# Zeroing of pT on GpSimd, preparation steps placed anew, and new orders on all engines

## The diff under test

All four engines get a new ORDER. The preparation steps stand elsewhere among the first images' phases, the steady part repeats with another interleaving, and the PSUM banks are given anew. GpSimd has a fourth preparation step, the zeroing of pT's last 32 partitions, which VectorE did in its last one; ScalarE waits for it ahead of the first image's exponentials. A tile idle_x is zeroed on VectorE and TensorE waits for it at its start; the idle products that would use it have counts of 0 everywhere, so none is issued.

```diff
 ORDER = {
     "pe": """
-tok@0 x1T@7 qk1@0 s1@67 s1@45 qk1@3 v1@2 tok@1 s1@67 qk1@0 s1@34 s1@12 s1@56 x1T@0 ctx@7 qk1@0 ctx@4 ctx@3 s1@56 s1@12 qk1@0
...
+tok@0 x1T@1 qk1@0 qk1@7 qk1@6 s1@45 s1@23 v1@1 tok@0 s1@67 s1@45 x1T@0 s1@12 s1@67 ctx@3 qk1@0 qk1@4 ctx@5 ctx@1 qk1@2 s1@67
...
# the steady part, one image (before) and one of two images that alternate (after)
-s1@67 s1@01 x1T@2 gT@3 ms@4 sm@5 sm sm ms ms ctx@2 o2@6 o2@7 rstd@5 rstd@6 qk1@3 rstd@4 gb@7 gb@5 ctx@0 ctx@1 o2@4 rstd@7
-gb@0 v2@6 s1@45 s1@23 qk1@1 wo@0 v1@6 v2@7 v2@1 tok@0 v2@7 rstd@6 s1@45 s2@23 qk1@7 rstd@1 proj@0 x2T@1 s2@67 s2@23 s2@45
-qk@1 qk@0 s1@67 s2@12 s2@34 qk@0 qk@5 qk@1 nmT@0 qk@2 st@01 st@34 st@67 st@01 st@23 st@45
+qk@6 st@45 st@23 st@01 st@45 st@23 st@01 s1@67 s1@45 ms@2 ms ms ctx@3 sm@0 sm sm qk1@1 gT@2 rstd@6 o2@7 o2@4 rstd@0 qk1@2
+rstd@7 gb@6 gb@0 rstd@5 o2@4 ctx@7 ctx@6 gb@4 rstd@0 v2@1 qk1@5 s1@23 s1@67 v2@4 wo@0 v1@1 tok@4 v2@0 rstd@7 s2@56 s2@34
+s1@12 proj@0 s2@56 s2@34 v2@7 x2T@2 s1@01 s2@56 s2@34 qk@7
...
     "dve": """
-fold tok prep prep prep x1T prep prep prep qk1 prep fold s1 s1 qk1 tok s1 qk1 s1 ctx s1 s1 x1T ctx ctx qk1 cl cl fold cl s1
...
-rstd rstd rstd s2 proj s2 s2 s2 s2 s2 nm nmT gl gate gate gate gs on on on proj
+prep fold prep prep tok prep prep prep x1T fold prep qk1 qk1 s1 s1 qk1 tok s1 s1 ctx ctx x1T s1 s1 fold ctx qk1 cl qk1 cl cl
...
# the last image's gate and variance steps on VectorE
-gate gate gate gs var rstd rstd on rstd on on rstd rstd rstd s2 proj
+gate gate gate var rstd gs rstd rstd on on rstd on rstd rstd s2 s2 proj
...
# the last image's products on TensorE
-gT@7 ms@6 sm@0 sm sm ms ms o2@1 o2@0 rstd@7 rstd@6 rstd@5 gb@4
+ms@3 ms ms sm@2 sm sm gT@0 rstd@1 o2@7 o2@1 rstd@0 rstd@7 gb@6
     "act": """
-prep nx1 x1T prep qk1 prep prep prep qk1 prep s1 s1 v1 qk1 s1 nx1 s1 x1T s1 s1 ctx qk1 ctx ctx qk1 s1 s1 v1 nx2 qk1 s1 x2T
+prep prep nx1 prep x1T prep qk1 prep qk1 prep qk1 s1 s1 v1 s1 nx1 s1 x1T s1 s1 qk1 ctx qk1 ctx ctx qk1 s1 s1 v1 nx2 s1 x2T
     "pool": """
-root1 nx1l h1b prep root1 prep nx1l prep h1b root2 nx2l root1 sq sq nx1l sq sq sq sq h2b bias bias bl bias bias h1b root2 bl
+root1 nx1l prep h1b prep root1 nx1l prep prep h1b root2 nx2l root1 h2b nx1l sq sq sq sq sq sq bias bias bl bl bias bias bias
...
-"prep": range(0, 3)
+"prep": range(0, 4)
...
+                if n == 3:
+                    pool.wait_ge(s_const, QK_READY)
+                    nc.gpsimd.memset(pT[96:128], 0.0).then_inc(s_values, 1)
+                    pool.wait_ge(s_values, PADDED2)
...
+            pe.wait_ge(s_idle, 1)
+            idle_products(banks[:, 7, :], IDLE_FIRST)
...
             def exp2(img, t):
                 if img == 0:
                     act.wait_ge(s_const, ROWS_READY)
+                    act.wait_ge(s_values, PADDED2)
...
+            V.memset(idle_x[:], 0.0).then_inc(s_idle, 1)
...
-                    V.memset(pT[96:128], 0.0)
```

More of the change, by code:

```diff
@@ L43 @@
 TOKENS_READY, LAYER1_READY, QK_READY, ROWS_READY = 1, 2, 3, 4
-VALUES_READY, OUTPUT_READY = 1, 2
+VALUES_READY, OUTPUT_READY, PADDED2 = 1, 2, 3
 HIGH_LAYER1, HIGH_VALUES, HIGH_OUTPUT = 4, 7, 9
@@ L50 @@
 SUM_SCALE = 4096.0
+IDLE_FIRST = 0
+IDLE_BEFORE = {"tok": 0, "x1T": 0, "qk1": 0, "s1": 0, "ctx": 0}
 PAD_SCORE = -1e30
@@ new lines @@
+ms ms ctx@3 sm@0 sm sm qk1@1 gT@2 rstd@6 o2@7 o2@4 rstd@0 qk1@2 rstd@7 gb@6 gb@0 rstd@5 o2@4 ctx@7 ctx@6 gb@4 rstd@0 v2@1
+qk1@5 s1@23 s1@67 v2@4 wo@0 v1@1 tok@4 v2@0 rstd@7 s2@56 s2@34 s1@12 proj@0 s2@56 s2@34 v2@7 x2T@2 s1@01 s2@56 s2@34 qk@7
+qk@2 qk@5 x1T@6 qk@3 nmT@4 qk@7 qk@5 st@01 st@23 st@45 st@01 st@23 st@45 s1@67 s1@01 ms@2 ms ms ctx@3 sm@4 sm sm qk1@5 gT@2
+rstd@6 o2@7 o2@6 rstd@7 qk1@4 rstd@6 gb@0 gb@7 rstd@1 o2@2 ctx@6 ctx@0 gb@7 rstd@5 v2@2 qk1@1 s1@34 s1@67 v2@0 wo@5 v1@2
+tok@0 v2@1 rstd@0 s2@67 s2@45 s1@23 proj@1 s2@67 s2@45 v2@0 x2T@3 s1@12 s2@67 s2@45 qk@0 qk@3 qk@6 x1T@7 qk@4 nmT@5 qk@0
@@ new lines @@
+x2T@3 s1@12 s2@67 s2@45 qk@0 qk@3 qk@6 x1T@7 qk@4 nmT@5 qk@0 qk@6 st@45 st@23 st@01 st@45 st@23 st@01 s1@67 s1@45 ms@2 ms ms
+ctx@3 sm@0 sm sm qk1@1 gT@2 rstd@6 o2@7 o2@4 rstd@0 qk1@2 rstd@7 gb@6 gb@0 rstd@5 o2@4 ctx@7 ctx@6 gb@4 rstd@0 v2@1 qk1@5
+s1@23 s1@67 v2@4 wo@0 v1@1 tok@4 v2@0 rstd@7 s2@56 s2@34 s1@12 proj@0 s2@56 s2@34 v2@7 x2T@2 s1@01 s2@56 s2@34 qk@7 qk@2
+qk@5 x1T@6 qk@3 nmT@4 qk@7 qk@5 st@01 st@23 st@45 st@01 st@23 st@45 s1@67 s1@01 ms@2 ms ms ctx@3 sm@4 sm sm qk1@5 gT@2
+rstd@6 o2@7 o2@6 rstd@7 qk1@4 rstd@6 gb@0 gb@7 rstd@1 o2@2 ctx@6 ctx@0 gb@7 rstd@5 v2@2 qk1@1 s1@34 s1@67 v2@0 wo@5 v1@2
@@ new lines @@
+tok@0 v2@1 rstd@0 s2@67 s2@45 s1@23 proj@1 s2@67 s2@45 v2@0 x2T@3 s1@12 s2@67 s2@45 qk@0 qk@3 qk@6 x1T@7 qk@4 nmT@5 qk@0
+qk@6 st@45 st@23 st@01 st@45 st@23 st@01 s1@67 s1@45 ms@2 ms ms ctx@3 sm@0 sm sm qk1@1 gT@2 rstd@6 o2@7 o2@4 rstd@0 qk1@2
+rstd@7 gb@6 gb@0 rstd@5 o2@4 ctx@7 ctx@6 gb@4 rstd@0 v2@1 qk1@5 s1@23 s1@67 v2@4 wo@0 v1@1 tok@4 v2@0 rstd@7 s2@56 s2@34
+s1@12 proj@0 s2@56 s2@34 v2@7 x2T@2 s1@01 s2@56 s2@34 qk@7 qk@2 qk@5 x1T@6 qk@3 nmT@4 qk@7 qk@5 st@01 st@23 st@45 st@01
+st@23 st@45 s1@67 s1@01 ms@2 ms ms ctx@3 sm@4 sm sm qk1@5 gT@2 rstd@6 o2@7 o2@6 rstd@7 qk1@4 rstd@6 gb@0 gb@7 rstd@1 o2@2
@@ new lines @@
+ctx@6 ctx@0 gb@7 rstd@5 v2@2 qk1@1 s1@34 s1@67 v2@0 wo@5 v1@2 tok@0 v2@1 rstd@0 s2@67 s2@45 s1@23 proj@1 s2@67 s2@45 v2@0
+x2T@3 s1@12 s2@67 s2@45 qk@0 qk@3 qk@6 x1T@7 qk@4 nmT@5 qk@0 qk@6 st@45 st@23 st@01 st@45 st@23 st@01 s1@67 s1@45 ms@2 ms ms
+ctx@3 sm@0 sm sm qk1@1 gT@2 rstd@6 o2@7 o2@4 rstd@0 qk1@2 rstd@7 gb@6 gb@0 rstd@5 o2@4 ctx@7 ctx@6 gb@4 rstd@0 v2@1 qk1@5
+s1@23 s1@67 v2@4 wo@0 v1@1 tok@4 v2@0 rstd@7 s2@56 s2@34 s1@12 proj@0 s2@56 s2@34 v2@7 x2T@2 s1@01 s2@56 s2@34 qk@7 qk@2
+qk@5 x1T@6 qk@3 nmT@4 qk@7 qk@5 st@01 st@23 st@45 st@01 st@23 st@45 s1@67 s1@01 ms@2 ms ms ctx@3 sm@4 sm sm qk1@5 gT@2
@@ new lines @@
+st@23 st@45 s1@67 s1@01 ms@2 ms ms ctx@3 sm@4 sm sm qk1@5 gT@2 rstd@6 o2@7 o2@6 rstd@7 qk1@4 rstd@6 gb@0 gb@7 rstd@1 o2@2
+ctx@6 ctx@0 gb@7 rstd@5 v2@2 qk1@1 s1@34 s1@67 v2@0 wo@5 v1@2 tok@0 v2@1 rstd@0 s2@67 s2@45 s1@23 proj@1 s2@67 s2@45 v2@0
+x2T@3 s1@12 s2@67 s2@45 qk@0 qk@3 qk@6 x1T@7 qk@4 nmT@5 qk@0 qk@6 st@45 st@23 st@01 st@45 st@23 st@01 s1@67 s1@45 ms@2 ms ms
+ctx@3 sm@0 sm sm qk1@1 gT@2 rstd@6 o2@7 o2@4 rstd@0 qk1@2 rstd@7 gb@6 gb@0 rstd@5 o2@4 ctx@7 ctx@6 gb@4 rstd@0 v2@1 qk1@5
+s1@23 s1@67 v2@4 wo@0 v1@1 v2@4 rstd@5 s2@23 s2@67 s1@01 proj@4 s2@23 s2@56 v2@7 x2T@4 s1@01 s2@23 s2@56 qk@7 qk@4 qk@2 qk@3
@@ new lines @@
+nmT@0 qk@1 qk@7 st@56 st@34 st@12 st@56 st@34 st@01 s1@56 s1@23 ms@7 ms ms ctx@4 sm@0 sm sm gT@1 rstd@7 o2@5 o2@6 rstd@7
+rstd@5 gb@3 gb@2 rstd@6 o2@0 ctx@1 ctx@7 gb@5 rstd@3 v2@2 v2@6 wo@7 v2@0 rstd@1 s2@23 s2@45 proj@0 s2@67 s2@12 v2@3 x2T@0
+s2@12 s2@67 qk@0 qk@5 qk@4 qk@3 nmT@2 qk@1 qk@0 st@67 st@45 st@23 st@01 st@67 st@45 ms@3 ms ms sm@2 sm sm gT@0 rstd@1 o2@7
+o2@1 rstd@0 rstd@7 gb@6 gb@5 rstd@4 o2@3 gb@2 rstd@1 v2@0 v2@7 v2@6 rstd@5 s2@34 s2@12 proj@0 s2@67 s2@45 v2@3 s2@67 s2@12
+nmT@0 st@67 st@45 st@23 st@01 st@67 st@45 sm@3 sm sm gT@2 o2@0 o2@1 gb@0 gb@7 o2@6 gb@7 proj@0
@@ L205 @@
[L205 to L209, removed]
@@ L215 @@
-s2 x2T proj s2 s2 s2 s1 s2 s2 nm nmT gl gate ctx gate gate s1 s1 x1T ctx gs var ctx rstd rstd on rstd qk1 on cl cl fold cl
-on s1 rstd s1 qk1 wo tok s1 rstd rstd qk1 s2 x2T proj s2 s2 s2 s1 s2 s2 nm nmT gl gate ctx gate gate s1 s1 x1T ctx gs var
-ctx rstd rstd on rstd qk1 on cl cl fold cl on s1 rstd s1 qk1 wo tok s1 rstd rstd qk1 s2 x2T proj s2 s2 s2 s1 s2 s2 nm nmT gl
-gate ctx gate gate s1 s1 x1T ctx gs var ctx rstd rstd on rstd qk1 on cl cl fold cl on s1 rstd s1 qk1 wo tok s1 rstd rstd qk1
-s2 x2T proj s2 s2 s2 s1 s2 s2 nm nmT gl gate ctx gate gate s1 s1 x1T ctx gs var ctx rstd rstd on rstd qk1 on cl cl cl on s1
@@ L220 @@
-rstd s1 qk1 wo s1 rstd rstd qk1 s2 x2T proj s2 s2 s2 s1 s2 s2 nm nmT gl gate ctx gate gate s1 s1 ctx gs var ctx rstd rstd on
-rstd on cl cl cl on rstd wo rstd rstd s2 x2T proj s2 s2 s2 s2 s2 nm nmT gl gate gate gate gs var rstd rstd on rstd on on
-rstd rstd rstd s2 proj s2 s2 s2 s2 s2 nm nmT gl gate gate gate gs on on on proj
+prep fold prep prep tok prep prep prep x1T fold prep qk1 qk1 s1 s1 qk1 tok s1 s1 ctx ctx x1T s1 s1 fold ctx qk1 cl qk1 cl cl
+s1 s1 qk1 wo tok s1 x2T s1 ctx ctx x1T s1 s1 fold var rstd rstd rstd ctx qk1 rstd cl qk1 cl cl rstd s1 s1 qk1 wo tok rstd s1
@@ new lines @@
+s2 s2 s2 s2 x2T s1 s2 s2 nm gl ctx nmT gate ctx gate x1T gate s1 s1 fold var rstd gs rstd rstd ctx on on qk1 rstd cl qk1 cl
+cl on rstd s1 s1 qk1 wo tok rstd s1 s2 s2 proj s2 s2 x2T s1 s2 s2 nm gl ctx nmT gate ctx gate x1T gate s1 s1 fold var rstd
+gs rstd rstd ctx on on qk1 rstd cl qk1 cl cl on rstd s1 s1 qk1 wo tok rstd s1 s2 s2 proj s2 s2 x2T s1 s2 s2 nm gl ctx nmT
+gate ctx gate x1T gate s1 s1 fold var rstd gs rstd rstd ctx on on qk1 rstd cl qk1 cl cl on rstd s1 s1 qk1 wo tok rstd s1 s2
+s2 proj s2 s2 x2T s1 s2 s2 nm gl ctx nmT gate ctx gate x1T gate s1 s1 fold var rstd gs rstd rstd ctx on on qk1 rstd cl qk1
@@ new lines @@
```

(67 more changed lines are left out.)

86 lines of the change are left out of this document (23 added, 63 removed).

## The program it belongs to

```python
h = tok(x)                                   # 197 tokens x 192
# attention 1, on layernorm(h)
scores = einsum('bhqe,bhke->bhqk', q, k) * scale
probs = softmax(scores, axis=2)              # over the queries
h = h + (probs @ v) @ Wo + bo
# attention 2, on x = layernorm(h)
q, k = layernorm(q) * w + b, layernorm(k) * w + b      # per head, width 64
attn = softmax(q * 64**-0.5 @ k.T)
o = attn @ v
gates = ...                                  # 2 shared heads, and the best 2 of 10 routed heads
h = h + (gates[..., None] * o) @ proj_w + proj_b
```

## Baseline

| | before |
|---|---|
| median of 3 executions | 756.04 us (755.83 to 757.22) |
| profiled execution | 755.51 us, span 753.7 us on its slowest core |
| spans of the 8 cores | 752.1 to 753.7 us |
| mean granted TensorE clock, cores 0 to 3 / 4 to 7 | 0.976 / 0.961 |
| TensorE busy | 694.4 us (92%) |
| VectorE, ScalarE, GpSimd busy | 570.3, 550.4, 417.4 us (76%, 73%, 55%) |

### Its profile

One profiled execution on the slowest core, in us unless ns is written; L12 is line 12 of the kernel. 1 busy time (PEld: TensorE's weight loads), 2 busy tenths in 40 slices (PEclk: granted clock), 3 DMA queues, 4 the chain that ended last, 5 costly groups with the idle time before them and its releaser, 6 DMA issues.

```text
span 753.7 us, 25054 instructions; the slowest of 8 cores (752.1 to 753.7 us)
## 1 busy us (share of the span) xinstructions
PE 694.4 (92%) x9720; PEld 587.6 (78%) x9720; DVE 570.3 (76%) x1644; ACT 550.4 (73%) x1621; POOL 417.4 (55%) x544
## 2 busy tenths in 40 slices
PE   4338788999999999999999999999999999999986
...
DVE  3685577888778787978877787879788777887562
ACT  1277777778787778878787877788787878875542
POOL 4413356574747656555737476565657374748451
PEclk9995899999999999999999999999999999999999
...
## 3 DMA queue, kind: packets, MB, share of 16 engines
...
## 4 chain that ended last, share of the span: by engine, by line
PE 76%; ACT 9%; DVE 6%; POOL 5%; issue 3%; DMA 1%; SPq 0%; POOLq 0%; ACTq 0%; DVEq 0%
PE banks L686 73%; ACT p L1032 3%; ACT parts L988 2%; ACT xn L988 2%; PE banks L723 2%; POOL qkb L663 2%; POOL qkn L658 1%; POOL parts L619 1%; POOL rstd L603 1%; ACT qkc L1044 1%; DMA ident<-in_ident 1%; POOL oT L677 1%; DVE pT L1188 1%; PE banks L861 0%; DVE nmax L1239 0%
## 5 line engine op out<-in xcount | busy, mean ns | idle before, releaser
L1032 ACT ACTIVATE p<-banks,nmax 99x197 f32<-99x197 f32 x384 | 157.0, 434 | 2.3 <-DVE nmax L1239 2.2
L658 POOL TENSOR_TENSOR qkn<-qkn,ln_b 128x396 f32<-128x396 f32 x96 | 88.8, 939 | 94.7 <-DVE qkn L1332 94.7
L686 PE MATMUL banks<-qkb 64*99 64x197 f16 x2304 | 128.9, 249 | 2.8 <-POOL qkb L663 2.2
L1239 DVE TENSOR_REDUCE nmax<-banks 99x4 f32<-99x788 f32 x96 | 92.1, 976 | 41.3 <-PE banks L686 41.3
L686 PEld LDWEIGHTS banks<-qkb 64*99 64x99 f16 x2304 | 106.6, 123 | 12.3 <-issue 5.3
L663 POOL TENSOR_TENSOR qkb<-qkn,qkb 128x396 f16<-128x396 f32 x96 | 89.8, 945 | 10.2 <-ACT qkb L1052 10.0
L686 PE MATMUL banks<-x2T,wqkc 128*128 128x198 f16 (+1 forms) x960 | 92.8, 251 | 1.9 <-DVE x2T L1275 1.1
L1338 DVE TENSOR_REDUCE nmax<-banks 99x4 f32<-99x788 f32 x96 | 89.3, 971 | 0.8 <-PE banks L686 0.6
L686 PEld LDWEIGHTS banks<-x2T,wqkc 128*128 128x128 f16 (+1 forms) x960 | 82.0, 98 | 6.9 <-issue 1.3
L1032 ACT ACTIVATION_READ_ACCUMULATOR p<-banks,nmax 99x1 f32 x384 | 83.1, 217 | 0.0
L652 POOL TENSOR_TENSOR sq<-qkc 128x396 f32<-128x396 f32 x96 | 78.6, 847 | 5.2 <-ACT qkc L1044 5.2
...
## 6 DMA issues: line engine op xcount, KB each, us to landing
...
```

The costliest lines, as they stand in the source:

```text
L658: nc.gpsimd.tensor_tensor(normed, normed, ln_b[:].unsqueeze(2).to_broadcast([128, 2, TP]), op=ALU.add).then_inc(s_qkb.up(), 1)
L686: return nc.tensor.matmul(o, l, r, start=first, stop=last)
L1032: last = nc.scalar.activation(p1[0:TC, h, c, :], o[0:TC, j, c * T:c * T + T], ACT.Exp, bias=nmax1[:, c, h:h + 1], accum_out=sum1[:, c, h:h ...
L1239: V.tensor_reduce(nmax1[:, :, 2 * n:2 * n + 2].rearrange("p c h -> p h c"), pair(img, "s1", n)[0:TC, :, 0:2 * T].rearrange("p h (c q) -> p ...
```

## On the chip

New time over old: 1.0156, so slower.

The changed kernel takes 768.02 us (766.29 to 770.38, 4 runs) against 756.20 us before (755.83 to 757.22): the ratio is 1.0156, with a 95% interval of 1.0121 to 1.0191. It is slower by 12 us.

The account below looks back on a forecast made before the run. TensorE was taken as busy without a gap between about 120 and 690 us, VectorE's preparation as binding the start; 756.0 - 1 (start) - 1.5 (clock) - 2.5 (end) = 751.0 us, range 743.5 to 757.5.

Parts of the forecast that it names:

- The steady part at no change, give or take 1.5 us: Between about 120 and 690 us: dependent steps keep room behind independent products, so no change, give or take 1.5 us.
- The zeroing holds VectorE's path for 4.0 us: At the start: zeroing pT delays the second image's fold and first row maxima by 4.0 us; GpSimd takes it off.
- The first image starts about 3 us later, behind the weight split: At the start: the first layer's weight split now precedes the first image's fold, costing about 3 us against the zeroing's gain.
- The start in sum, 1 us and 1.5 us for the clock: At the start: direct balance gains near 1 us; fuller TensorE work raises the clock, 1.5 us counted of about 3.
- The end, 2.5 us from the variance step ahead of the gate step: At the end: mean-square products before sums, variance before gate, start GpSimd's last chain earlier; at least 2.6 us, 2.5 counted.
- The way to the other side: Later second-image token product, low clock: start loses 2 us, 16 images 0.2 us each, no end gain; about 761 us; slower 0.20.

## Review

### Why the prediction was wrong

The forecast was 751.0 us, faster by 5; the kernel took 768.0 us against 756.2, slower by 12. The main cause is a collision on VectorE that the new steady order makes. The step that scales the values by 1/sum has two inputs in SBUF; beside a GpSimd instruction that reads SBUF it is held off, and its median went from 218 to 872 ns. VectorE was 79 us longer busy for the same 1644 instructions. In the new order a stretched step stands ahead of two others for which TensorE waits, the copy of the row maxima and the gating of the outputs, 28 waits and 16.2 us in sum. With two moves in VectorE's list alone, the third scaling step of an image into a gap of GpSimd and the copy of the row maxima ahead of the first, the new kernel took 751.5 us (ratio to the old kernel 0.9938, 0.9919 to 0.9958).

Point by point:

- **The steady part at no change, give or take 1.5 us, since every dependent step has room behind independent products: this is the step that failed.** I had counted products between a step and its reader, with each step as long as in the old trace, and concluded that everything has room. Twelve images took 513.9 instead of 497.6 us, 42.8 instead of 41.5 each. What showed it to be the order: with the new start and the old order behind it, the kernel took 748.3 us, and an image 41.5 us. What showed it to be GpSimd's reads: when each of GpSimd's squares was replaced by two fills, together as long, which read nothing, the two steps beside them fell from 2.62 and 2.01 us to 0.63 us each. What showed that it was on the path: with the third one moved into a gap of GpSimd the kernel took 760.8 us, and with the copy of the maxima ahead of the first as well 751.5 us, 41.8 us an image. Of the 1.3 us more for each image 1.0 us is idle time of TensorE; the other 0.3 us is counted as busy in matmuls (41.7 instead of 41.4 us) and went when the third step was moved (41.4 again). The wait there splits a group of 32 products, 0.88 and 0.88 us instead of 1.55, which is 0.2 of the 0.3 us. What the 751.5 us kernel keeps above the old one is idle time, 0.4 us an image instead of 0.1, in a wait for a step that normalises q and k.
- The Trainium skill's page "SBUF — State Buffer" (section "SBUF: two separate sides") says that VectorE and GpSimd share one port pair as an exclusive lock for a whole instruction, taken by a VectorE step in a 2-port mode or with two SBUF inputs, the latter only against a GpSimd instruction that reads SBUF. The traces agree for two SBUF inputs: 0.63 us for four scaling steps beside fills, 2.0 to 2.8 us beside squares and low parts. The statistics of h, with one input, took 0.62 us beside a GpSimd addition and as long without one.
- **The zeroing holds VectorE's path for 4.0 us: right in kind.** With that part alone the old kernel took 754.3 us; the ratio of 0.9951 makes it 3.7 us less, and the first image's maxima came 2.7 us earlier.
- **The first image starts about 3 us later, behind the weight split: right in kind.** Its fold stood at 24.1 instead of 19.0 us, of which 1.5 us was there ahead of the split already, and its copy of the turned input at 41.6 instead of 38.4 us. It did not matter as I had charged it: the second image's fold was done at 42.9 instead of 55.1 us and its token sum came at 52.1 instead of 60.6 us, 8.5 us earlier, since VectorE no longer has the zeroing and the last q/k split ahead of it.
- **The start in sum, 1 us and 1.5 us for the clock: mis-sized.** The first image's maxima were turned at 118.1 instead of 129.0 us, 10.9 us earlier, and 6.8 to 10.9 us earlier in the profiles of the six kernels with this start; with the new start alone the time fell by 8 to 9 us (748.3 us, ratio 0.9889). The granted clock rose where I had argued (0.84 instead of 0.65 between 60 and 80 us), but fell ahead of it (0.83 instead of 1.00 between 20 and 40, 0.76 instead of 0.84 between 40 and 60). How much of the gain is the clock's alone was not tried.
- **The end, 2.5 us from the variance step ahead of the gate step: mis-sized.** The order came as described, and the variance step stood 8.7 us behind the fifteenth image's maxima instead of 10.9. But the last image's maxima came 30.2 us behind them instead of 29.0, and from the fifteenth image's maxima to the end it took 53.4 instead of 53.8 us. The gate step stands ahead of most of the steps that normalise q and k in the new order as well. The chain after shows the new order of the two, and GpSimd's q/k steps with the outputs' low parts now in between:

```profile
720.03 0.37 DVE lnvar L1344
...
722.83 1.32 DVE rsumT L1387
...
726.88 1.80 POOL qkb L671 x2
728.68 0.90 POOL oT L685
729.58 1.60 POOL qkn L666 x2
731.18 1.74 POOL oT L685 x2
```

  TensorE's waits for the outputs' low parts rose from 2.7 to 4.0 us there. The stretch from the thirteenth to the fifteenth image's maxima, which I had not costed apart, took 79.3 instead of 73.2 us; in the 751.5 us kernel it took 75.0 and with the new start alone 73.2, so most of that is the same collision.
- **The way to the other side: right in its kind, wrong in its parts.** It had a small wait in each image, of 0.2 us, and a start 2 us later, 761 us. The waits were there, 1.0 us an image and so five times as large, and the start was earlier.
